# Turning the value block: TensorE transposes against VectorE's 32x32 transposes with two transfers through DRAM

**Trace summary.** One profiled execution on the slowest core, in us unless ns is written; L12 is line 12 of the kernel. 1 busy time (PEld: TensorE's weight loads), 2 busy tenths in 40 slices (PEclk: granted clock), 3 DMA queues, 4 the chain that ended last, 5 costly groups with the idle time before them and its releaser, 6 DMA issues.

```text
span 1472.7 us, 22421 instructions
## 1 busy us (share of the span) xinstructions
PE 1431.1 (97%) x7364; PEld 1182.9 (80%) x7364; DVE 1054.6 (72%) x1770; ACT 801.7 (54%) x2120; POOL 740.3 (50%) x646
## 2 busy tenths in 40 slices
PE   6899999999999999999999999999999999998998
PEld 4688888888888888878888888888888888877787
DVE  6787677677677777767777776777776777877764
ACT  3555555555555555566555555555555555555441
POOL 4555645555455645556554554545455554543021
PEclk9999999999999999999999999999999999999999
DMA  9401010101001010100201010100101010100011
GB/s 352 160 1 44 30 43 28 43 28 41 30 0 43 29 44 29 43 30 30 78 24 43 30 44 28 43 28 4 58 10 43 28 43 29 44 1 1 1 58 58
DMA packets 48751, 64.25 MB, mean 44 GB/s; under 512 B 5790, under 2 KB 22302, under 8 KB 48684
## 3 DMA queue, kind: packets, MB, share of 16 engines
q1 hardware_dynamic: 48684, 63.41, 13.2%
HBM read 59.21 MB, written 4.19 MB: 43 GB/s over the span
## 4 chain that ended last, share of the span: by engine, by line
PE 72%; DVE 9%; ACT 7%; POOL 6%; issue 5%; DMA 1%; SPq 0%; DVEq 0%; POOLq 0%; ACTq 0%
PE rings L437 27%; PE p_w L647 18%; PE p_s L444 11%; PE p_o L623 5%; PE p_o L632 3%; POOL kT_lo L1395 3%; PE p_t L475 3%; ACT p_s L744 2%; POOL swap L1391 2%; DVE p_s L1055 1%; DVE nmax L1057 1%; ACT swap L731 1%; ACT swap L730 1%; PE rings L588 1%; PE rings L569 1%
## 5 line engine op out<-in xcount | busy, mean ns | idle before, releaser
L437 PE MATMUL rings<-hT,wq_s_hi 128*128 128x512 f32 x1024 | 324.7, 394 | 2.3 <-DVE rot L1041 1.4
L1391 POOL TENSOR_TENSOR swap<-swap,tab 128x512 f32<-128x512 f32 x129 | 167.6, 1299 | 254.0 <-ACT swap L731 254.0
L744 ACT ACTIVATE p_s<-p_s,nmax 128x128 f32<-128x128 f32 x512 | 174.8, 342 | 166.8 <-DVE nmax L1057 166.8
L1046 DVE TENSOR_TENSOR rot<-rot,swap 128x512 f32<-128x512 f32 x160 | 180.7, 1129 | 62.0 <-POOL swap L1391 56.3
L437 PEld LDWEIGHTS rings<-hT,wq_s_hi 128*128 128x128 f32 x1024 | 188.5, 189 | 38.2 <-DVE rot L1041 1.8
L647 PE MATMUL p_w<-wo_s_hi,oT_hi 128*128 128x512 f32 x512 | 212.2, 415 | 4.2 <-DVE oT_lo L1198 2.4
L647 PE MATMUL p_w<-wo_s_hi,oT_lo 128*128 128x512 f32 x512 | 201.4, 393 | 0.0
L647 PE MATMUL p_w<-wo_s_lo,oT_hi 128*128 128x512 f32 x512 | 200.4, 391 | 0.0
L437 PE MATMUL rings<-hT,wq_s_lo 128*128 128x512 f32 x512 | 200.2, 391 | 0.0
L735 ACT CAST q_hi<-rot 128x512 fp32r<-128x512 f32 x128 | 79.6, 622 | 198.2 <-DVE rot L1046 197.5
L1041 DVE TENSOR_TENSOR rot<-rings,tab 128x512 f32<-128x512 f32 x160 | 110.5, 690 | 65.8 <-ACT swap L731 64.0
(11 more groups left out here) (226 smaller groups left out, 3226.8 us busy)
## 6 DMA issues: line engine op xcount, KB each, us to landing
wq_in<-in_L_attn_wq SPq DMA_DIRECT2D x16, 1024.0 KB, 5.5
wo_in<-in_L_attn_wo SPq DMA_DIRECT2D x16, 1024.0 KB, 5.2
acc<-in_L_attn_x SPq DMA_DIRECT2D x7, 1024.0 KB, 9.8
wm<-in_L_wmod SPq DMA_DIRECT2D x6, 1024.0 KB, 13.7
wk_in<-in_L_attn_wk SPq DMA_DIRECT2D x16, 256.0 KB, 5.8
wv_in<-in_L_attn_wv SPq DMA_DIRECT2D x16, 256.0 KB, 6.2
out<-rot SPq DMA_DIRECT2D x8, 256.0 KB, 2.0
out<-yo SPq DMA_DIRECT2D x8, 256.0 KB, 2.0
```

The source lines that it names most:

```text
L437: mm = pe.matmul(dst[:, :], lhs, hT[b_next][rhs][:, k, :], start=(at == 0), stop=(at == MM - 1))
L744: nc.scalar.activation(p_s[:, h, 0:P], p_s[:, h, 0:P], ACT.Exp, bias=nmax[:, h:h + 1], accum_out=rsum[:, h:h + 1]).then_inc(exped, 1)
L1046: nc.vector.tensor_tensor(rot[par][:, :], rot[par][:, :], swap[par][:, :], ALU.add).then_inc(rope_sum, 1)
L1391: nc.gpsimd.tensor_tensor(swap[par][:, :], swap[par][:, :], sin, ALU.mult).then_inc(sin_done, 1)
```

**Starting point.**

| what | before |
| --- | --- |
| time, median of 3 runs | 1476.01 us (1474.19 to 1478.98) |
| profiled execution: its time and its span | 1474.42 us, 1472.7 us |
| TensorE (PE) busy | 1431.1 us, 97% |
| VectorE (DVE) busy | 1054.6 us, 72% |
| ScalarE (ACT) busy | 801.7 us, 54% |
| GpSimd (POOL) busy | 740.3 us, 50% |
| TensorE's granted clock | 0.997 of full speed |

**Reference program.**

```python
mod = (_silu(L0_c) @ L0_wmod).reshape(B, 6, 1, -1)          # sa, ca, ga, sb, cb, gb
h = _layernorm(x) * (1 + ca) + sa
q, k, v = h @ wq, h @ wk, h @ wv                             # rotary embedding on q and k
scores = einsum('bqhgd,bshd->bhgqs', q, k) * HEAD_DIM ** -0.5
allowed = (j <= i) & (j > i - 128)
attn = softmax(where(allowed, scores, neg))
x = x + ga * (einsum('bhgqs,bshd->bqhgd', attn, v) @ wo)
h = _layernorm(x) * (1 + cb) + sb
base_out = h @ W_base.T + b_base
expert_out = einsum('ner,eor->no', (h @ A) * combine, B) * 2.0   # combine: top 2 of softmax(h @ W_router.T)
x = x + gb * (base_out + expert_out)
```

**Change tried.** The four TensorE transposes at the start of a step go, and with them the ring block that took their result: the ring has six blocks per step and not seven. In place of its plain copy of the value bank to SBUF, VectorE writes the bank through 32x32 transposes, with the columns of the bank read in strides of four. A transfer then stores this tile to a DRAM scratch tensor, and a second one loads it back, regrouped, into a tile v_raw in SBUF, in pieces of 128 elements. ScalarE makes the high part from v_raw, VectorE the low part and the differences; the extra copy v_nat goes. The first portion of the projections grows from 9 to 12 matmuls, and the second shrinks from 9 to 6. Both transfers go through the SyncE queue, in order with the weight loads. The small tiles of the router now lie in v_raw, which is free by then.

```diff
@@ -46,16 +46,15 @@
 THETA = 10000.0
 
 
-RING = ["VT", "Q0", "Q1", "Q2", "K", "Q3", "V"]
-RING_START = 2 * KT + 6
 PROJ = ["Q0", "Q1", "Q2", "K", "Q3", "V"]
+RING_START = 2 * KT + len(PROJ)
 ROTATED = [name for name in PROJ if name != "V"]
 
 DONE = {0: [[], [0]], 1: [[1], [2]], 2: [[3], [4]], 3: [[], []]}
 SIN_ON_DVE = 4
 MM = 3 * KT
 
-CUTS = [0, 9, 18, 28, 39, 51, 60, 65, 72]
+CUTS = [0, 12, 18, 28, 39, 51, 60, 65, 72]
 
 WO_PIECES, QKV_PIECES = GQ, GQ + 2
 NAMES = ["Q0", "Q1", "Q2", "Q3", "K", "V"]
@@ -132,7 +131,9 @@
         kT = pair("kT", [P, S])
         v = pair("v", [P, QB, HD])
         vd = pair("vd", [P, QB - 1, HD])
-        v_nat, v_diff = sb("v_nat", [P, QB - 1, HD]), sb("v_diff", [P, QB - 1, HD])
+        v_diff = sb("v_diff", [P, QB - 1, HD])
+        v_raw = sb("v_raw", [P, QB * HD])
+        bounce = nc.dram_tensor("bounce", (QB, 32, QB, P), F32, kind="Internal").ap()
         wq_s = pair("wq_s", [P, KT, GQ * HD])
         wk_s = pair("wk_s", [P, KT, HD])
         wv_s = pair("wv_s", [P, KT, HD])
@@ -186,12 +187,11 @@
         vv = vT.rearrange("p (t n) -> p t n", t=QB)
         vvT = kT
         yo = [rot[0], rot[1], over("yo2", "v_hi", [P, D]), over("yo3", "v_lo", [P, D])]
-        logits, top = sb("logits", [P, QB, NE]), sb("top", [P, QB, 8])
-        at = sb("at", [P, QB, 8], U32)
-        at_f = sb("at_f", [P, QB, 2])
-        lead, share = sb("lead", [P, QB]), sb("share", [P, QB, 2])
-        eq, mix = sb("eq", [P, QB, NE]), sb("mix", [P, QB, NE])
-        lane = sb("lane", [P, QB, NE])
+        small = [v_raw[:, i * QB * NE:(i + 1) * QB * NE].rearrange("p (t e) -> p t e", e=NE) for i in range(8)]
+        logits, top, eq, mix, lane = small[:5]
+        at = small[5].bitcast(U32)
+        at_f, share = small[6][:, :, 0:2], small[7][:, :, 0:2]
+        lead = v_raw[:, 8 * QB * NE:8 * QB * NE + QB]
 
         rings = ps("rings", [P, 2, 512])
         ring = [rings[:, i, :] for i in range(2)]
...
@@ -280,6 +281,13 @@
         def q_or_k(half, parity, i):
 
             return kT[half][:, :] if PROJ[i] == "K" else q2[parity][half][:, PIECE[PROJ[i]], :]
+
+        def by_blocks(tile):
+
+            return tile.rearrange("p (a t i) -> p t a i", a=QB, t=QB)
+
+        def by_rows(tile):
+            return tile.rearrange("p t (a i) -> p t a i", a=QB)
 
         def keys_before(r):
 
@@ -341,11 +349,34 @@
                 def reload_x(b):
                     sp.dma_start(acc[:, b * QB:(b + 1) * QB, :], x_rows[:, b * QB:(b + 1) * QB, :]).then_inc(x_loaded[b], 16)
 
-                for b in range(PAIR):
-                    sp.wait_ge(proj_ready, rows_at(b) + KT)
-                    reload_x(b)
+                def move_values(n, s):
+
+                    sp.wait_ge(proj_freed, n + 1)
+                    sp.dma_start(bounce.rearrange("a j b n -> (a j) (b n)"), vT[:, :]).then_inc(v_out, 16)
+                    sp.wait_ge(v_out, s * 16 + 16)
+                    sp.dma_start(v_raw[:, :].rearrange("p (a n) -> p a n", a=QB),
+                                 bounce.rearrange("a j b n -> (j b) a n")).then_inc(v_moved, 16)
+
+                sp.wait_ge(proj_ready, rows_at(0) + KT)
+                reload_x(0)
+                move_values(KT + PROJ.index("V"), 0)
+                sp.wait_ge(proj_ready, rows_at(1) + KT)
+                reload_x(1)
 
                 def group(G, half, kind):
+                    loads(G, half, kind)
+                    for b in range(PAIR):
+                        if kind == "last" and b == 1:
+                            return
+                        move_values(ring_at(G, b, "V"), step(G, b) + 1)
+                        if kind == "ln":
+                            sp.wait_ge(spare_turned, spare_at(f"L{PAIR + b}{KT - 1}"))
+                            reload_x(PAIR + b)
+                        if kind == "last":
+                            for row in (0, P // 2):
+                                sp.dma_start(b_base_in[row:row + 1, :], b_base.unsqueeze(0)).then_inc(b2_loaded, 16)
+
+                def loads(G, half, kind):
                     sp.wait_ge(w_split, G * PIECES + QKV_PIECES)
                     if kind == "last":
                         sp.dma_start(w_nat[:, :, :], w_base.rearrange("(t p) d -> p t d", p=P)).then_inc(w2_loaded, 16)
@@ -353,21 +384,12 @@
                         for t in range(KT):
                             sp.dma_start(b_nat[:, t, :, :], lora_b[:, t * P:(t + 1) * P, :].rearrange("e p r -> p e r")).then_inc(w2_loaded, 16)
                         sp.dma_start(r_nat, w_router).then_inc(w2_loaded, 16)
-
-                        sp.wait_ge(proj_ready, ring_at(G, 0, "V") + 1)
-                        for row in (0, P // 2):
-                            sp.dma_start(b_base_in[row:row + 1, :], b_base.unsqueeze(0)).then_inc(b2_loaded, 16)
                         return
                     g = 0 if kind == "ln" else G + (1 - HKV * half)
 
                     load_qkv(g)
                     sp.wait_ge(w_split, G * PIECES + (QKV_PIECES + WO_PIECES))
                     load_wo(g)
-                    if kind == "ln":
-                        for b in range(PAIR, B):
-                            sp.wait_ge(spare_turned, spare_at(f"L{b}{KT - 1}"))
-                            reload_x(b)
-
                 groups(sp, group)
 
 
...
@@ -581,12 +603,6 @@
                             name = SPARE_SPOTS.get((kind, b, r, part))
                             if name is not None:
                                 turn_spare(name)
-
-                        n = ring_at(G, b, "VT")
-                        pe.wait_ge(proj_freed, n)
-                        for t in range(QB):
-                            mm = pe.transpose(bank(b, "VT")[:, t * P:(t + 1) * P], vT[:, t * P:(t + 1) * P], ident)
-                        mm.then_inc(proj_ready, 1)
 
                         def gap(i):
                             if idle:
@@ -875,15 +891,13 @@
                             k = slot(G, b, r)
                             early, late = [SPARE_SPOTS.get((kind, b, r, part)) for part in (0, 1)]
                             if r == 0:
-                                act.wait_ge(proj_ready, ring_at(G, b, "VT") + 1)
-                                natural = bank(b, "VT")
-                                nc.scalar.copy(v[0][:, :, :], natural[:, :]).then_inc(v_hi, 1)
-                                nc.scalar.copy(v_nat[:, :, :], natural[:, 0:(QB - 1) * HD]).then_inc(v_kept, 1)
-                            if r == 0 and b == 0:
-                                act.wait_ge(wo_loaded, G * 16 + 16)
-                                act.wait_ge(wo_done, k + 1)
-                                for piece in wo_hi[:2]:
-                                    weight_hi(piece)
+                                if b == 0:
+                                    act.wait_ge(wo_loaded, G * 16 + 16)
+                                    act.wait_ge(wo_done, k + 1)
+                                    for piece in wo_hi[:2]:
+                                        weight_hi(piece)
+                                act.wait_ge(v_moved, step(G, b) * 16 + 16)
+                                nc.scalar.copy(by_rows(v[0]), by_blocks(v_raw)).then_inc(v_hi, 1)
                             if r < QB - 1:
                                 exps(k + 1)
                             if r == 0:
@@ -1045,6 +1059,11 @@
                     dve.wait_ge(proj_freed, n + 1)
                     nc.vector.tensor_tensor(rot[par][:, :], rot[par][:, :], swap[par][:, :], ALU.add).then_inc(rope_sum, 1)
 
+                def turn_values(bank):
+
+                    nc.vector.transpose(vT[:, :].rearrange("p (b t i) -> p b t i", b=QB, t=QB),
+                                        bank.rearrange("p (t j b) -> p b t j", t=QB, b=QB)).then_inc(proj_freed, 1)
+
                 def fold_max(k, r):
 
                     dve.wait_ge(scores_ready, k + 1)
...
@@ -1279,15 +1298,11 @@
                             if r < QB - 1 or not idle:
                                 fold_max(k + 1, (r + 1) % QB)
                             if r == 0:
-                                natural = bank(b, "VT")
                                 dve.wait_ge(v_hi, step(G, b) + 1)
-                                dve.wait_ge(v_kept, step(G, b) + 1)
-                                nc.vector.tensor_tensor(v[1][:, :, :], natural[:, :], v[0][:, :, :].bitcast(F32),
+                                nc.vector.tensor_tensor(by_rows(v[1]), by_blocks(v_raw), by_rows(v[0]).bitcast(F32),
                                                         ALU.subtract).then_inc(v_lo_done, 1)
-                                nc.vector.tensor_tensor(v_diff[:, :, :], natural[:, HD:QB * HD], v_nat[:, :, :],
+                                nc.vector.tensor_tensor(by_rows(v_diff), by_blocks(v_raw)[:, 1:QB], by_blocks(v_raw)[:, 0:QB - 1],
                                                         ALU.subtract).then_inc(vd_ready, 1)
```

(16 more changed lines are left out.)

**Forecast.** TensorE bounds the kernel (97% busy), but the step's head hangs on VectorE and ScalarE; removed transposes save at most about 14 us of 1476, late values cost 12 to 25 us net over 31 steps: 1494 us, 1468 to 1522 in eight of ten.

**Effect.** New time over old: 1.0169, so slower.

The changed kernel takes 1500.91 us (median; 1498.1 to 1504.28) against 1475.12 us before in the same comparison: ratio 1.0169, 95% interval 1.0149 to 1.019. The profiled span grew from 1472.7 to 1500.2 us, by 27.5 us.

A forecast was written before the change was run, and what follows sets the result against it.

The forecast's parts named there:

- The delay: Step's head: after block transpose, store (2.0 us), load (2.3 us) and three 0.1 us hand-overs, values back at about 309.3 to 309.6.
- The path: Step's head: exponentials, probabilities, head output's residual, then output projection; almost no slack, so all come 0.4 to 0.7 us late.
- TensorE's wait: Before the output projection: TensorE arrives 0.44 us early and stands about 0.9 to 1.1 us.
- the sum: Attention loop: each step grows by some 0.4 to 0.8 us; over 31 steps 12 to 25 us, nearer the upper end.
- GpSimd and v_lo: Half of the steps: GpSimd's weight splitting may stretch the new SBUF-sourced v_lo and v_diff; no size given.
- The other side's price: Step's head: transpose, store and load under about 4.2 us make removed transposes pure gain, about 1465 us; faster 0.2.

**Why the prediction was right, and where steps of it missed.**

**What slowed the kernel.** The value block now reaches ScalarE only when a store to DRAM and a load back have landed, one after the other, and ScalarE's work on it stands ahead of the exponentials that the head of every step depends on. With that wait alone taken away (so that the regrouping across partitions is left out), and transposes, SBUF reads and transfers all kept, the kernel took 1478.25 us in place of 1500.91: taking the wait away gives back 22.7 of the 25.8 us by which the kernel became slower. Making the store twice lengthened the kernel by a further 77 us: in steps whose clock stayed full, the 2.0 us of the extra store came out as 2.03 and 2.11 us of step, so no slack is left in that wait.

**The delay: right within 0.1 us.** It was forecast from a 256 KB store that landed in 2.0 us, a 192 KB load in 2.3 us, a little more for pieces of 512 bytes, and hand-overs, that the values would be back 4.6 to 4.9 us after the block transpose. In one step of the trace after it was 4.98 us (306.75 to 311.73), in the step before that 4.83. Two terms were off and partly cancel: the load landed in 2.8 us (median) and not 2.3 to 2.6, and the hand-overs, which the prediction put at 0.1 us with no row behind it, took 0.02 us. The block transpose took 0.71 us, where 0.68 was taken. By its own terms the exponentials would come 0.3 to 0.6 us late, where it wrote 0.4 to 0.7: the end of v_hi, the high part of the value block, is put 0.05 us later than they add up to. The Trainium skill's page "DMA: Bandwidth & Descriptors", section "Anatomy of one DMA — SWDGE (gpsimd) path", puts a transfer of GpSimd's queue at about 2.0 us plus its bytes over 436 GB/s. By that, as an estimate, each of these would take 2.6 us; the trace, on SyncE's queue, has 2.01 and 2.91, so one is 0.6 us shorter and the other 0.3 us longer, and only the sum comes near.

**The path: right, but TensorE's wait was put in one place.** That VectorE's and ScalarE's chain to the output projection had no slack was read from TensorE starting 0.25 us behind the end of oT_lo, the low part of the head output. In the step looked at, exponentials, oT_lo and projection all moved by the same 0.67 us, counted from the emptying of the value bank. TensorE's waits for oT_lo at the projection went from 4 (2.4 us in all) to 25 (12.5 us). But it was forecast to stand 0.9 to 1.1 us there, and in the ordinary steps for which the profile lists this wait it stood 0.43 to 0.57 us. Ordinary steps grew by 0.49 us on average, where 0.4 to 0.8 was forecast; with the 0.44 us of the removed transposes some 0.9 us are lost in a step, so the rest must lie earlier. The profile lists a part of it, at the value product: waits for v_hi (8.3 us in 10) and for v_lo, the low part of the value block (2.9 us in 3).

**What the sum left out, and where luck helped.** The forecast of 1494 us is 18 us over the kernel before: the middle of the 12 to 25 us that the prediction gave for the loop, though it said "nearer the upper end". The 29 steps between the first and the last of the loop grew by 18.8 us (1202.7 to 1221.5). That the two agree so closely is in part luck. At the 0.49 us of an ordinary step 31 steps give 15 us; six longer steps added 7.6 us, in three of which a store took 2.8 to 3.3 us, where the sum had 2.0 for every one. And the sum had no term for the order of SyncE's queue. The value transfers of a step stand in it ahead of the weights of the next group, and before the last group this put off the loads for the second half from 1276 to 1323 us. TensorE stood 5.4 us for the router's weights and went on at a granted clock of 0.50, and the last step of the loop grew by 6.5 us. With those loads alone moved ahead, the kernel took 1496.07 us, 5 us less. The forecast lay 7 us under the measured time; this last step, and 2.2 us behind the loop, are what it lacked.

**GpSimd and v_lo: the step failed for the kernel as changed.** The prediction thought that GpSimd's weight splits might stretch VectorE's v_lo and v_diff in half of the steps. In the changed kernel v_lo took 0.69 us in 29 of 32 steps, because the wait pushes it behind the split (in one step GpSimd ended at 311.92 and v_lo began at 312.38). The collision is real but comes in every second step only once the wait is gone: v_lo then took about 1.45 us there, and leaving out two of the four splits brought the kernel, with the late weights issued early in both, from 1473.2 to 1463.34 us, while the same omission in the kernel before changed nothing (1476.16 us). In the two profiles 7.3 us of the fall lie in steps 2 to 30; 3.1 us lie in steps 1 and 31, where the granted clock differed (0.97 and 1.00), and are not shown to come from the split. The page "SBUF — State Buffer" of the Trainium skill, section "Who interferes with whom", says that a VectorE instruction with two SBUF inputs contends with a GpSimd instruction that reads SBUF, and one with at most one such input doesn't (outside its two-port modes). The traces agree: v_lo reading both operands from SBUF took 1.44 to 1.49 us over a split in the ordinary steps, and reading one from PSUM it took 0.68 to 0.69 us in every step before, beside the same splits.

**The other side's price was too good.** It was said that if the transfers were quick enough the removed transposes would be pure gain and the kernel would take about 1465 us. Without the wait, it took 1478.25 us; with the late weights issued early as well, 1473.2, 0.2% under before. Steps without a split over v_lo did gain the forecast 0.44 us (41.13 to 40.69), the ordinary ones with a split over it nothing (41.3 us). Only with GpSimd out of v_lo's way as well did most of the gain appear, 1463.34 us, 11 of the 14 us that 32 times 0.44 us would give. Moving v_lo's source from PSUM to SBUF had a price that this sentence left out.

Not tried: a way to turn the block that lands sooner, and a larger first portion of projections to cover the wait.

**What to carry to other kernels.**

Taking work from the busiest engine gains only if what replaces it still lands ahead of the wait that ends last: find the chain behind the next stop of that engine, and put the new path's full latency against its slack. Here it was 6.3 us from the start of the block transpose to the end of v_hi (0.71 + 2.01 + 2.91 + 0.62 and hand-overs), where without the wait the exponentials start 5.1 us after the same point. A transfer put into a shared queue delays what is written behind it, so look at the queue's next entries too, above all at the last round. And an operand moved from PSUM to SBUF can start to collide with GpSimd.

**What was not expected of the hardware.**

- VectorE's subtraction of two 128x512 SBUF tiles took 0.68 us alone and 1.48 us when it began under GpSimd's subtractions (2.55 us for two); with one operand in PSUM it took 0.68 us beside the same subtractions.
- VectorE's block transpose of 128x512 float32 out of PSUM, read in strides of four, took 0.705 us (median), next to 0.680 for a plain copy of the same bank.
- In the kernel with two stores, after TensorE had stood 2.49 us, the granted clock was 0.50 of full speed (1.2 of 2.4 GHz) in the stretch from 196 to 198 us and full again from 200 us on; over its span it ran at 0.964, the kernel before at 0.997. Ordinary steps in which the clock stayed full grew by 2.03 and 2.11 us from the second store, most of the others by 2.4 to 2.9 us.
